# Last pair's division in the Wo stage, a spread by identity, and expert ranks in squares

**Profiler page.** How to read it: one execution, slowest core, us unless ns; L and a number is a source line. 1 busy time by engine, 2 the same in 40 slices (tenths; PEclk the granted TensorE clock), 3 DMA queues, 4 the chain that set the end, 5 groups by cost and what they waited for, 6 DMA issues and landing times. The chain is left out here.

```text
span 2041.5 us, 26881 instructions
## 1 busy us (share of the span) xinstructions
PE 1986.4 (97%) x9709; PEld 1523.2 (75%) x9709; DVE 1238.1 (61%) x1308; ACT 991.7 (49%) x1077; POOL 742.4 (36%) x329
## 2 busy tenths in 40 slices
PE   9999999889999999999999999988999999999998
PEld 7888888766666666666666666545889999999886
DVE  4322221267787767787777787785756666666555
ACT  4211111156666666666666676653634544444441
POOL 0000000027877777787677786661000000000200
PEclk9999999999999999999999999998999999999998
DMA  7334312400012100311012200014735555444471
GB/s 282 130 133 145 113 62 103 179 25 21 27 67 73 45 27 27 113 38 56 6 47 93 70 6 6 6 57 175 272 135 185 185 185 183 180 178 152 155 249 55
DMA packets 63006, 216.72 MB, mean 106 GB/s; under 512 B 5377, under 2 KB 23297, under 8 KB 55489
## 3 DMA queue, kind: packets, MB, share of 16 engines
q1 hardware_dynamic: 62912, 215.54, 29.6%
HBM read 179.34 MB, written 36.18 MB: 106 GB/s over the span
## 5 line engine op out<-in xcount | busy, mean ns | idle before, releaser
L689 POOL TENSOR_TENSOR xa_sums<-xa_sums,stage 128x1024 f32<-128x1024 f32 x150 | 362.2, 2415 | 80.5 <-ACT stage L633 75.4
L879 PE MATMUL xa_o_ps<-stage,xa_v 128*128 128x512 f32 x768 | 364.1, 597 | 6.9 <-ACT stage L633 6.9
L747 DVE TENSOR_TENSOR xa_peak<-xa_s_ps,xa_peak 128x1024 f32<-128x1024 f32 x224 | 274.3, 1224 | 139.7 <-PE xa_s_ps L113 139.3
L111 PE MATMUL xa_s_ps<-xa_qT_hi,split 128*128 128x512 f32 x544 | 312.1, 574 | 9.7 <-ACT xa_rows L609 4.6
L609 ACT ACTIVATE xa_rows<-xa_s_ps 128x1024 f32<-128x1024 f32 x208 | 213.5, 1027 | 143.6 <-DVE xa_peak L747 113.8
L766 DVE TENSOR_TENSOR xa_rows<-xa_rows,xa_r_ps 128x1024 f32<-128x1024 f32 x208 | 248.4, 1195 | 0.0
L879 PEld LDWEIGHTS xa_o_ps<-stage,xa_v 128*128 128x128 f32 x768 | 144.4, 190 | 129.6 <-issue 110.8
L113 PE MATMUL xa_s_ps<-xa_qT_hi,split 128*128 128x512 f32 x544 | 214.4, 394 | 0.0
L112 PE MATMUL xa_s_ps<-xa_qT_lo,split 128*128 128x512 f32 x544 | 212.2, 390 | 0.0
L689 POOL TENSOR_TENSOR xa_sums<-xa_sums,xa_probs 128x1024 f32<-128x1024 f32 x75 | 179.0, 2387 | 28.1 <-ACT xa_probs L633 24.2
L633 ACT ACTIVATE stage<-xa_rows 128x1024 f32<-128x1024 f32 x144 | 152.2, 1057 | 67.8 <-DVE xa_rows L766 65.4
(11 more groups left out here) (298 smaller groups left out, 4563.6 us busy)
## 6 DMA issues: line engine op xcount, KB each, us to landing
pair_raw<-in_w_qk SPq DMA_DIRECT2D x15, 2048.0 KB, 7.7
pair_raw<-in_w_gv SPq DMA_DIRECT2D x15, 2048.0 KB, 7.7
full<-in_wo SPq DMA_DIRECT2D x16, 1024.0 KB, 5.0
pair_raw<-in_w_out SPq DMA_DIRECT2D x16, 1024.0 KB, 5.0
xa_w_raw<-in_wq SPq DMA_DIRECT2D x15, 1024.0 KB, 5.5
full<-in_ctxT SPq DMA_DIRECT2D x7, 2048.0 KB, 8.5
kT_hi_scratch<-kv_k_hi SPq DMA_DIRECT2D x32, 256.0 KB, 2.2
kT_lo_scratch<-kv_k_lo SPq DMA_DIRECT2D x32, 256.0 KB, 3.5
```

The lines of the kernel that those rows point to most:

```text
L111: pe.matmul(out, w_hi, m_hi, start=first, stop=False)
L689: pool.tensor_tensor(sums[:, :, :], sums[:, :, :], probs[j % KEEP], ALU.add).then_inc(added, 1)
L747: dve.tensor_tensor(peak[:, :, :], s_ps[:, 2 * b:2 * b + 2, :], peak[:, :, :], ALU.max).then_inc(peak_done, 1)
L879: last = pe.matmul(o_ps[:, :], v[:, at], probs[j % KEEP][:, t, :], start=j == 0 and t == 0, stop=j == J - 1 and t == 1)
```

**Old kernel.**

| what | before |
| --- | --- |
| median of 3 runs | 2043.46 us (2041.3 to 2802.07) |
| profiled execution | 2043.28 us, span 2041.5 us |
| PE busy | 1986.4 us (97%) |
| DVE busy | 1238.1 us (61%) |
| ACT busy | 991.7 us (49%) |
| POOL busy | 742.4 us (36%) |
| granted TensorE clock | 0.99 |

**Reference program.**

```python
scores = jnp.einsum('bqhgd,bkhd->bhgqk', q, k) * scale
attn = jax.nn.softmax(scores.astype(jnp.float32), axis=-1).astype(q.dtype)
out = jnp.einsum('bhgqk,bkhd->bqhgd', attn, v)
return out.reshape(b, q_len, N_HEADS * HEAD_DIM) @ Wo
...
logits = flat @ Wr.T
topk_vals, topk_idx = jax.lax.top_k(logits, TOP_K)
sparse = sparse.at[rows, topk_idx].set(topk_vals)
gates = jax.nn.softmax(sparse, axis=-1)
mid = jnp.einsum('tf,erf->ter', flat, A)
all_deltas = jnp.einsum('ter,eor->teo', mid, B) * SCALE
delta = jnp.sum(gates[:, :, None] * all_deltas, axis=1)
...
x = x + _L0_xattn_ref(_layernorm(x, axis=-1), ctx_4096, L0_xattn_Wq, L0_xattn_Wk, L0_xattn_Wv, L0_xattn_Wo)
x = x + _L0_attn_ref(_layernorm(x, axis=-1), L0_attn_qkv_w, L0_attn_out_w, L0_attn_gate_w, L0_attn_norm_w)
x = x + _L0_ffn_ref(_layernorm(x, axis=-1), L0_ffn_A, L0_ffn_B, L0_ffn_Wr)
```

**Change tried.** The spread multiplies each 128-query column of maxima, broadcast as a weight, by the identity, in four products; ScalarE's scaled identities are gone, and FILL is 8. At the end of cross-attention ScalarE copies the last pair's raw output and its sums into SBUF; reciprocals, division and store are done in steps 2 to 5 of the Wo stage. The mixture compares all pairs of logits in whole squares, loads the table of the exponential ahead, and writes its gates with two broadcast copies; keep_clock runs 10 products in place of 18.

```diff
-FILL = 12
+FILL = 8
...
-            store_o(sp, LAST, LAST % 2)
...
-        def act_diag(act, n):
-            act.wait_ge(max_ready, n + 1)
-            for b in range(W // P):
-                act.activation(diag[:, b * P:(b + 1) * P], ident[:, :], ACT.Copy,
-                               scale=max_q[:, b:b + 1]).then_inc(diag_ready, 1)
...
             slots(act, act_slot)
+            act.wait_ge(pv_done, J * PAIRS)
+            act.wait_ge(o_stored[0], 16 * (PAIRS // 2) + 16)
+            act.activation(o_out, o_ps[:, :], ACT.Copy).then_inc(o_copied, 1)
+            act.wait_ge(sum_spread, PAIRS)
+            act.activation(last_pair.sums, t_ps[:, :], ACT.Copy).then_inc(last_pair.copied, 1)
...
+            if not first:
+                dve.wait_ge(spread, n)
             dve.tensor_reduce(max_q[:, :], t_ps[:, :].rearrange("p (b n) -> p b n", n=P), AX.X, ALU.max).then_inc(max_ready, 1)
...
             slots(dve, dve_slot)
-            for c in range(W // P):
-                dve_inverse(dve, LAST, c)
-            dve.wait_ge(inverse_ready, 4 * PAIRS + 4)
-            dve.wait_ge(pv_done, J * PAIRS)
-            dve.wait_ge(o_stored[0], 16 * (PAIRS // 2) + 16)
-            dve.tensor_tensor(o_out, o_ps[:, :], inverse[:, :], ALU.mult).then_inc(o_ready, 1)
...
-            pe.wait_ge(diag_ready, (W // P) * (n + 1))
+            pe.wait_ge(max_ready, n + 1)
             if not first:
                 pe.wait_ge(shifted, J * n)
-            pe.matmul(r_ps[:, :], ones[:, :], diag[:, :], start=True, stop=True).then_inc(spread, 1)
+            for b in range(W // P):
+                last = pe.matmul(r_ps[:, b * P:(b + 1) * P], max_q[:, b:b + 1].to_broadcast([P, P]), ident[:, :],
+                                 start=True, stop=True)
+            last.then_inc(spread, 1)
...
+                if last_pair is not None and i == 2:
+                    last_pair.store(sp)
                 prefetch(sp, i)
...
                     proj.low(dve, s, s % 2)
+                    if s < 2 + W // P:
+                        last_pair.dve_inverse(dve, s - 2)
+                    if s == 1 + W // P:
+                        last_pair.dve_output(dve)
...
+class LastPair:
+    def __init__(self, a, shared, oT_dram, stored):
+        self.out, self.oT_dram, self.stored = shared.out, oT_dram, stored
+        self.sums = shared.stage[:, 0:W]
+        self.inverse = shared.stage[:, W:2 * W]
+        self.copied = a.sem("last_copied")
+        self.inverted = a.sem("last_inverted")
+        self.ready = a.sem("last_ready")
+    def dve_inverse(self, dve, c):
+        at = slice(c * P, (c + 1) * P)
+        dve.wait_ge(self.copied, 1)
+        dve.reciprocal(self.inverse[:, at], self.sums[:, at]).then_inc(self.inverted, 1)
+    def dve_output(self, dve):
+        out = self.out[:, :, :].rearrange("p h n -> p (h n)")
+        dve.wait_ge(self.inverted, W // P)
+        dve.tensor_tensor(out, out, self.inverse, ALU.mult).then_inc(self.ready, 1)
+    def store(self, sp):
+        sp.wait_ge(self.ready, 1)
+        sp.dma_start(self.oT_dram[HEADS - 2:HEADS].rearrange("h p n -> p h n"), self.out[:, :, :]).then_inc(self.stored, 16)
...
-            keep_clock(pe, ahlT_ps[:, :], wra_hi[:, 0, :], hT_hi[:, 0:2, :], 18)
-            pe.wait_ge(gr_ready, QT * EXPERTS)
+            keep_clock(pe, ahlT_ps[:, :], wra_hi[:, 0, :], hT_hi[:, 0:2, :], 10)
+            pe.wait_ge(gr_ready, QT)
...
+            act.wait_ge(lm_copied, 1)
+            act.activation(e[:, 0, :], earlier[:, 0, 0, :], ACT.Exp).then_inc(exp_ready, 1)
...
-            dve.memset(beaten[:, :, :, :], 0.0).then_inc(lm_copied, 1)
+            for i in range(EXPERTS):
+                for value, to in ((1.0, slice(0, i)), (0.0, slice(i, EXPERTS))):
+                    if to.start < to.stop:
+                        dve.memset(earlier[:, :, i, to], value).then_inc(lm_copied, 1)
+            set_up = 2 * EXPERTS - 1
...
+            square = [P, QT, EXPERTS, EXPERTS]
+            own = lm[:, :, :].unsqueeze(3).to_broadcast(square)
+            other = lm[:, :, :].unsqueeze(2).to_broadcast(square)
+            dve.tensor_tensor(level[:, :, :, :], own, other, ALU.is_equal).then_inc(small, 1)
+            dve.tensor_tensor(below[:, :, :, :], own, other, ALU.is_lt).then_inc(small, 1)
+            dve.wait_ge(small, 2)
+            dve.tensor_tensor(level[:, :, :, :], level[:, :, :, :], earlier[:, :, :, :], ALU.mult).then_inc(small, 1)
+            dve.wait_ge(small, 4)
+            dve.tensor_tensor(below[:, :, :, :], below[:, :, :, :], level[:, :, :, :], ALU.add).then_inc(small, 1)
+            dve.wait_ge(small, 5)
+            dve.tensor_reduce(rank[:, :, :], below[:, :, :, :], AX.X, ALU.add).then_inc(small, 1)
+            dve.wait_ge(small, 6)
+            dve.wait_ge(exp_ready, 1 + QT)
+            dve.scalar_tensor_tensor(out=ec[:, :, :], in0=rank[:, :, :], scalar=2.0, in1=e[:, :, :], op0=ALU.is_lt,
+                                     op1=ALU.mult).then_inc(small, 1)
+            dve.wait_ge(small, 7)
+            dve.tensor_reduce(total[:, :], ec[:, :, :], AX.X, ALU.add).then_inc(small, 1)
+            dve.wait_ge(small, 8)
+            dve.reciprocal(inverse[:, :], total[:, :]).then_inc(small, 1)
+            dve.wait_ge(small, 9)
+            dve.scalar_tensor_tensor(out=gates[:, :, :], in0=ec[:, :, :], scalar=LORA_SCALE,
+                                     in1=inverse[:, :].unsqueeze(2).to_broadcast([P, QT, EXPERTS]), op0=ALU.mult,
+                                     op1=ALU.mult).then_inc(small, 1)
+            dve.wait_ge(small, 10)
             for t in range(QT):
-                for j in range(EXPERTS):
-                    for rows, op in ((slice(j + 1, EXPERTS), ALU.is_le), (slice(0, j), ALU.is_lt)):
-                        if rows.start < rows.stop:
-                            dve.tensor_scalar(beaten[:, t, rows, j], lm[:, t, rows], lm[:, t, j:j + 1], None, op).then_inc(small, 1)
-                            count += 1
-            dve.wait_ge(small, count)
-            dve.tensor_reduce(rank[:, :, :], beaten[:, :, :, :], AX.X, ALU.add).then_inc(small, 1)
-            dve.wait_ge(small, count + 1)
-            dve.tensor_scalar(chosen[:, :, :], rank[:, :, :], 2.0, None, ALU.is_lt).then_inc(small, 1)
-            dve.wait_ge(small, count + 2)
-            dve.wait_ge(exp_ready, QT)
-            dve.tensor_tensor(ec[:, :, :], e[:, :, :], chosen[:, :, :], ALU.mult).then_inc(small, 1)
-            dve.wait_ge(small, count + 3)
-            dve.tensor_reduce(total[:, :], ec[:, :, :], AX.X, ALU.add).then_inc(small, 1)
-            dve.wait_ge(small, count + 4)
-            dve.reciprocal(inverse[:, :], total[:, :]).then_inc(small, 1)
-            dve.wait_ge(small, count + 5)
-            for t in range(QT):
-                dve.tensor_scalar(gates[:, t, :], ec[:, t, :], inverse[:, t:t + 1], LORA_SCALE,
-                                  ALU.mult, ALU.mult).then_inc(small, 1)
-            dve.wait_ge(small, count + 5 + QT)
-            for t in range(QT):
-                for x in range(EXPERTS):
-                    r = slice(x * LORA, (x + 1) * LORA)
-                    dve.tensor_scalar(gr[:, t, r], ones[:, 0:LORA], gates[:, t, x:x + 1], None, ALU.mult).then_inc(gr_ready, 1)
+                dve.tensor_copy(gr[:, t, :].rearrange("p (x r) -> p x r", r=LORA),
+                                gates[:, t, :].unsqueeze(2).to_broadcast([P, EXPERTS, LORA])).then_inc(gr_ready, 1)
```

More of the change, by code:

```diff
@@ L454, in starts_piece, with cross_attention @@
     return j == 0 or j in ENDS
-def cross_attention(nc, wq, k_drams, v_dram, hT_hi, hT_lo, ident, ones, oT_dram, shared, proj):
+def cross_attention(nc, wq, k_drams, v_dram, hT_hi, hT_lo, ident, ones, oT_dram, shared, proj, last_pair):
     with ExitStack() as ctx:
@@ L482, in cross_attention @@
         max_q = a.sb("max_q", [P, W // P])
-        diag = a.sb("diag", [P, W])
         o_raw = a.sb("o_raw", [P, W])
@@ L506, in cross_attention @@
         max_ready = a.sem("max_ready")
-        diag_ready = a.sem("diag_ready")
         spread = a.sem("spread")
@@ L656, in act_slot @@
             if has_next:
-                act_diag(act, n + 1)
                 act_output(act, n, not has_prev)
@@ L670, in _ @@
                     act_weight(act, 2)
-            act_diag(act, 0)
             act_exp(act, 0, 0, True)
             slots(act, act_slot)
+            act.wait_ge(pv_done, J * PAIRS)
[3 more added lines that the diff above has]
+            act.activation(last_pair.sums, t_ps[:, :], ACT.Copy).then_inc(last_pair.copied, 1)
         def pool_weight(pool, m):
@@ L756, in dve_peak, with dve_max @@
             dve.tensor_tensor(peak[:, 0, :], s_ps[:, 2 * b + 1, :], peak[:, 0, :], ALU.max).then_inc(peak_done, 1)
-        def dve_max(dve, n):
+        def dve_max(dve, n, first=False):
             dve.wait_ge(peak_turned, n + 1)
+            if not first:
+                dve.wait_ge(spread, n)
```

(33 more changed lines are left out.)

**Effect.** The edit hardly moved the run time (-0.49%).

The changed kernel takes 2032.82 us (median of 5 runs, 2030.6 to 2035.3) against 2043.46 us before (5 runs); the ratio is 0.9951, with a 95% interval of 0.9938 to 0.9964. One of the 5 runs before, at 2802.07 us, was in a slow state and is left out of the ratio. The changed kernel is faster by about 10 us, or half a per cent. Its profiled execution took 2032.95 us, with a span of 2031.1 us.

What follows compares the result with a forecast made beforehand. TensorE, busy for 97% of the span, was taken to bound the kernel. The terms 3.3 + 2.5 + 1.7 - 1.5 gave 6 us, with 1 to 2 us perhaps spared behind the Wo wait; forecast 2036.5 us, range 2032 to 2041.5 us.

Steps and rivals of the forecast that it cites:

- The end of cross-attention: Ahead of Wo, one ScalarE copy replaces four reciprocals (3.39 us) and the division (0.69 us), saving 2.8 to 3.5 us.
- the moved reciprocals would be hidden: In the Wo steps, about 0.85 us of added VectorE time a step should hide behind the slower TensorE.
- The two turns without queries: At two of sixteen turns TensorE waits 4.2 us in all; removing 1.28 us of activations from each saves about 2.5 us.
- the query tiles already cover the chain at the other turns: At the turns where TensorE does not wait for the scaled identities, a lower FILL brings nothing.
- The cost of the spread: At each turn, eight 128-column passes take near 0.1 us more than two long ones, about 1.5 us over sixteen turns.
- The mixture: In its exposed chain, twelve comparisons become four operations and eight gate copies become two, saving about 1.7 us.
- The clock behind the wait: Wo products start 0.43 us apart for about 4 us, then 0.23; a shorter wait may spare 1 to 2 us.
- The strongest way to the other side: Broadcast weights load slowly and unhidden, 1.5 us more at each of sixteen turns, giving about 2061 us; no separate chance given.
- the three waits: Places where TensorE stands still or waits: the end of cross-attention, the turns and the mixture; only there can the change win.

**Why the prediction was right, and where its sum was off.**

The main cause of the gain: TensorE is busy for 97% of the span, and the change shortened three waits in which it stood still. The largest was ahead of the Wo stage, 5.0 us before and 0.9 us after; with the last pair's part of the change alone the kernel took 2036.65 us, against 2042.21 us before, which is 5.6 of the 9.4 us that all parts gave against the same median. That part pays twice: the wait itself gave 4.1 us, and Wo's first products, at a granted clock of 0.50 before, ran at 1.00 and gave 2.0 us more (1.4 us against the kernels with the spread's or the mixture's part alone, where the idle wait was as long and the clock behind it 0.65). That the idle time costs the clock was shown with the wait left as long as it was: 18 products whose results nobody reads, put into it in the kernel before, brought Wo's first 4 us from 0.50 to 1.00, and the kernel took 2040.33 us against 2044.38 us.

The Trainium skill ("TensorE: Matmul & The Clock Gate", Part 1: The HAM clock gate) says that the lower clock is the default and that activity releases it. The kernels with the same 5 us ahead of Wo agree: behind the idle wait Wo's first products ran at 0.50 to 0.65, behind the filled one at 1.00.

Point by point:

- The end of cross-attention was to give 2.8 to 3.5 us, from the reciprocals and the division less one ScalarE copy. It gave 4.1 us. The copy took 0.60 us, as foreseen, which leaves 3.5 us of saving in these operations; what the sum left out is the way from the stage's last operation to the next stage. Before, the division ended at 1399.50, the store was issued at 1399.52 and the first Wo product came at 1400.36, 0.86 us behind the division; now it comes 0.3 us behind the copy. That the store, which no longer ends the stage, makes this difference was only argued.
- That the moved reciprocals would be hidden held: the even steps of Wo take 81.0 us with them, and 81.0 us too in the kernel without them whose wait ahead of Wo was filled.
- The two turns without queries were to give 2.5 us; their waits fell from 4.2 to 1.6 us, 2.6 us.
- That the query tiles already cover the chain at the other turns, so that neither the shorter chain nor the lower FILL brings anything there, held: with both changed together these turns got no shorter. The cost of the spread was foreseen as 0.1 us a turn, 1.5 us in all. An ordinary turn costs 0.04 us (60.73 us from one maximum to the next, in place of 60.69), but at the two places where the loop over key heads returns to its start the intervals grew from 61.74 to 62.59 and from 61.80 to 63.04 us. With the first-to-15th stretch 2.4 us longer, in the changed kernel as with the spread's part alone, the term was too small and stood in the wrong place. With the spread's part alone the kernel took 2040.14 us against 2042.21 us, a difference that its interval (0.9984 to 1.0003) doesn't clear.
- The mixture was to give 1.7 us; its chain fell from 4.6 to 2.3 us. The comparisons and the gate copies, which the term counted, gave 1.9 us (0.99 and 0.90), and the operations that were merged between them, which it didn't count, 0.4 us.
- The clock behind the wait was put at 1 to 2 us as an extra; it gave 2.0 us in Wo against the kernel before.
- Left out of the sum: TensorE's clock elsewhere. In the two profiled executions it gave 1.2 us in the mixture's first products and 2.0 us in its last twelve, and took back 1.2 and 0.9 us in stretches that the change doesn't touch, whose mean granted clock was 1.00 before and 0.99 after. It would be wrong to book the last twelve to the change: they ran at 0.53 before and at 1.00 in the changed kernel, but at 0.78 with the mixture's part alone and at 1.00 with the spread's part alone.
- The strongest way to the other side, slow loading of the broadcast weights, would have added 1.5 us a turn. The eight passes took 1.05 us in a turn with queries, where the two long ones took 1.02 us, so that this did not come about.

So the three waits were named rightly, the loop's returns were missed, and the middle of the forecast, 2036.5 us, was 3.7 us too high: two gains, at the end of cross-attention and in the mixture, were sized too small, and so was the price at the other turns; the clock outside Wo was not in the sum. Luck had a part in it: the median of 2032.82 us lies only 0.8 us inside the lower end of the forecast's range, and two of the five runs (2030.6 and 2031.47 us) lie below it. The parts add up: the last pair's, the mixture's and the spread's, each tried alone, gave 5.6, 2.7 and 2.1 us by their medians, which makes 10.4 us, within the noise of the 9.4 us that they gave together.

**What to carry to other kernels.**

Where one engine bounds a kernel that runs in stages, look at what stands behind its last instruction of a stage: what needs no result of that stage at once can be copied out and finished inside the next, where the other engines have time. Price such a wait with the clock of the products behind it, and try to fill it with unread products before it is rebuilt: here this alone gave 4.0 us by the medians, of which 2.0 us are seen in the products right behind the wait. Shortening a chain that the bounding engine already covers with other work gives nothing, as at the turns with queries.

**What the runs showed of the hardware.**

The time of one kernel and its mean granted clock vary together from run to run, by nearly as much as the change is worth. In 33 runs, the kernel before took 2038.57 to 2046.58 us. Its runs with a mean granted clock of 0.993 had a median of 2039.35 us (4 runs), those with 0.991 of 2041.74 us (8 runs), those with 0.989 of 2045.64 us (8 runs). The changed kernel at 0.993 had 2032.88 us (2 runs) and at 0.991 2035.3 us (1 run; the other two, at 0.994, have no match): at equal mean clock it is 6.4 us faster by these few runs, near what the removed waits less the turns' price make (4.1 + 2.6 + 2.3 - 2.4 = 6.6 us), and the rest of the gain goes with a mean clock of 0.993 in place of 0.991. The Trainium skill ("TensorE: Matmul & The Clock Gate", What's actually happening) says that how many products run at the lower clock differs between runs of one kernel. These runs agree, with mean clocks of 0.989 to 0.993 for one kernel.

The clock at the mixture's first products, some 600 us behind Wo, went with the wait ahead of Wo in all seven profiles. With the wait idle and long (the kernel before, and those with the spread's or the mixture's part alone) these products ran at 0.50; with it short (the changed kernel, and the last pair's part alone) at 0.65 and 0.68; with it filled by unread products (the two kernels that have them) at 1.00. Over 22 of the 24 products, that was 4.5 us, 3.5 to 3.6 us, and 2.4 to 2.5 us; it would explain the part of the filling's gain that Wo's rows don't. TensorE's own wait right ahead of these products was 2.8 us in all seven. How the one could bring about the other, no run here shows; it is one profile of each kernel, and chance isn't ruled out.

At the two returns of the loop TensorE waits for nothing that the profile names: 1.7 us in all before, 1.8 to 2.3 us in the four other kernels whose spread is the old one, 3.7 us in both with the new one. Why the new spread makes these returns longer stays open.
